# An edge-softmax graph layer: the radial net in pairs of tiles, other prefetches and one combined row load

## What was changed

The radial net works on pairs of tiles: `z1` and `z2` fill one bank each with 512 columns, `radial` makes two products of 512 columns in the two halves of the array's rows, and they run up to three pairs ahead. `rads`, `hotT`, `hot` have four buffers and are made two tiles at a time. `hotT` is one comparison on VectorE and no longer two ScalarE passes; the ones column of `wval` comes out of the product on VectorE, as `vals` holds ones. The weights and relative places of four items are one row load from `edge_rows`; stores cover two tiles; the loads of `attr` run seven tiles ahead. The softmax's small products lie in spare columns of `rad_ps`, and several waits are gone. The condition on the load of a destination block is the same as before.

```diff
-LAG = 28
+LAG = 30
...
+    edge_rows = dram("edge_rows", (NI, ROW_W))
...
-            rel_bc = tb("rel_bc", [P, U, TE], bf16)
-            ea_bc = tb("ea_bc", [P, U, TE])
+            rows_bc = tb("rows_bc", [P, 2, 4, ROW_W])
...
+                def load_attr(g, j, attr_v):
+                    t = G * g + j
+                    u = t % UA
+                    items = steer_to(g, j)
+                    if t >= UA and t % 2 == 0:
+                        need(sp, s_z1, (t - UA) // 2 + 1)
+                    rows = slice(2 * RAD * (j % 2), 2 * RAD * (j % 2 + 1))
+                    for i, (c, b) in enumerate(items):
+                        sp.dma_start(attr[rows, 2 * (u // 2) + i], attr_v[bass.ds(c, 1)].rearrange("o f e -> (o f) e")).then_inc(s_attr[u // 2], 16)
+                    to_come[t] = [b for c, b in items]
+                def load(g, j):
                     t = G * g + j
                     u = j % U
...
+                    k = t // 2
                     need(sp, s_D, t - U + 1)
-                    for i, (c, b) in enumerate(items):
+                    for i, b in enumerate(to_come.pop(t)):
                         rows = msg_dst[bass.ds(b, 1)].rearrange("o p c -> p (o c)")
                         slot = win[:, u, i].rearrange("p n c -> p (n c)").bitcast(f32)
                         if t < U:
-                            sp.dma_start(slot, rows).then_inc(s_win[u], 16)
+                            sp.dma_start(slot, rows).then_inc(s_rows[k % 2], 16)
                         else:
-                            sp.dma_start(slot, rows, cond=(b != held[u, i])).then_inc(s_win[u], 16)
+                            sp.dma_start(slot, rows, cond=(b != held[u, i])).then_inc(s_rows[k % 2], 16)
                         held[u, i] = b
...
+                    if t % 2 == 0:
+                        need(sp, s_rads, k - 1)
+                        sp.dma_start(rows_bc[:, k % 2].rearrange("p i w -> p (i w)"),
+                                     edge_rows.rearrange("(k i) w -> k (i w)", i=4)[bass.ds(k, 1), :].broadcast_to((P, 4 * ROW_W))).then_inc(s_rows[k % 2], 16)
...
+                def prepare_hotT(g, j):
+                    t = G * g + j
+                    k = t // 2
+                    dve.wait_ge(s_rows[k % 2], 80 * (k // 2) + 80)
+                    dve.tensor_scalar(hotT[:, j % 4:j % 4 + 2].rearrange("p n (i e) -> p (n i) e", i=2), rows_bc[:, k % 2, :, 0:REL_W].bitcast(bf16),
+                                      row_number[:, :], None, ALU.is_equal).then_inc(s_hotT, 1)
                 def scale_rad(g, j):
                     t = G * g + j
...
+                    k = t // 2
+                    dve.wait_ge(s_rad, k + 1)
+                    dve.scalar_tensor_tensor(rads[:, j % 4:j % 4 + 2].rearrange("p n (i e) -> p (n i) e", i=2),
+                                             rad_ps[:, :, :].rearrange("p n (i e) -> p (n i) e", i=2), b3[:, :],
+                                             rows_bc[:, k % 2, :, REL_W:ROW_W], ALU.add, ALU.mult).then_inc(s_rads, 1)
+                def mark(g, j):
+                    a = G * g + j
+                    u = j % 4
+                    if a + LAG - 2 >= NTILE:
+                        need(dve, s_agg, a - 2)
+                    dve.tensor_tensor(hot[:, u:u + 2].rearrange("p n s q -> p (n s) q"), iota_row[:, :].unsqueeze(1).broadcast_to((P, 2 * SUB, P)),
+                                      rel_tab[:, bass.ds(SUB * a, 2 * SUB)].unsqueeze(2).broadcast_to((P, 2 * SUB, P)), ALU.is_equal).then_inc(s_hot, 1)
                 def weigh(g, j):
                     a = G * g + j
...
+                    u = j % 4
+                    if a + LAG - 1 >= NTILE:
+                        need(dve, s_agg, a - 2)
+                        if j == 0:
+                            dve.wait_ge(s_wT, g + 1)
+                    slot = G * (g % 2) + j
+                    for n in range(2):
+                        at = 32 * ((j + n) % 4) + H * (j // 4)
+                        last = dve.tensor_tensor(wval[:, u + n], vals[:, slot + n],
+                                                 wT[:, :, at:at + H].unsqueeze(3).broadcast_to((P, SUB, H, HV)), ALU.mult)
+                    last.then_inc(s_wv, 1)
                 def accumulate(g, j):
...
                 def step(g, j):
                     t = G * g + j
-                    q = j % 2
                     if there(t):
                         dve.wait_ge(s_xT, t + 1)
...
+                        dve.tensor_tensor(msgT[:, j % 2], xT_ps[:, :], rads[:, j % 4], ALU.mult).then_inc(s_msg, 1)
+                    if group(g - 1) and j == 14:
+                        soft(g - 1, j)
                     if there(t - LAG):
                         accumulate(*later(g, j, -LAG))
-                    if group(g - 1):
+                    if j % 2 == 0:
+                        if there(t) and there(t + 2):
+                            prepare_hotT(*later(g, j, 2))
+                        if there(t + 2 - LAG):
+                            mark(*later(g, j, 2 - LAG))
+                    elif there(t + 1 - LAG):
+                        weigh(*later(g, j, 1 - LAG))
+                    if group(g - 1) and j != 14:
                         soft(g - 1, j)
                     if there(t):
-                        dve.wait_ge(s_a, t + 1)
                         dve.wait_ge(s_sil, t + 1)
                         dve.scalar_tensor_tensor(sil[:, j % 8], a_ps[:, :], 0.25, sil[:, j % 8], ALU.mult, ALU.add).then_inc(s_al, 1)
-                        if there(t + 1):
+                        if j % 2 and there(t + 1):
                             scale_rad(*later(g, j, 1))
+                dve.memset(vals[:, :, :, :, AH], 1.0)
                 dve.memset(run[:, R - 1, 1], 0.0)
                 dve.memset(carry[:, :], -BIG).then_inc(s_clear, 1)
                 dve.wait_ge(s_clear, 1)
+                prepare_hotT(0, 0)
                 scale_rad(0, 0)
                 stream(dve, step)
             @block.scalar
             def _(act):
...
+                def first(k):
+                    act.wait_ge(s_z1, k + 1)
+                    act.activation(h1[:, :, :, :].rearrange("p i r e -> p r i e"), z_ps[:, 0, :].rearrange("p (r i e) -> p r i e", r=2, i=2),
+                                   ACT.Silu, bias=b1[:, :]).then_inc(s_h1, 1)
+                def second(k):
+                    act.wait_ge(s_z2, k + 1)
+                    act.activation(h2[:, :], z_ps[:, 1, :], ACT.Silu, bias=b2[:, :]).then_inc(s_h2, 1)
...
+                    if there(t - 1):
+                        copy_values(*later(g, j, -1))
+                    if there(t) and j % 2 == 0:
+                        k = t // 2
+                        if k + 1 < NPAIR:
+                            second(k + 1)
+                        if k + 2 < NPAIR:
...
             def _(pe):
-                def z1(g, j):
+                def z1(k):
+                    u = k % (UA // 2)
+                    pe.wait_ge(s_attr[u], 64 * (k // (UA // 2)) + 64)
+                    for r in range(2):
+                        last = pe.matmul(z_ps[:, 0, CE * r:CE * (r + 1)], lhsT=w1[:, r], rhs=attr[:, 2 * u:2 * u + 2].rearrange("p i e -> p (i e)"),
+                                         start=True, stop=True)
+                    last.then_inc(s_z1, 1)
+                def z2(k):
+                    pe.matmul(z_ps[:, 1, :], lhsT=w2[:, :], rhs=h1[:, :, :, :].rearrange("p i r e -> p (i r e)"), start=True, stop=True).then_inc(s_z2, 1)
+                def radial(k):
+                    for n in range(2):
+                        rows = slice(FC * n, FC * (n + 1))
+                        last = pe.matmul(rad_ps[:, n, :], lhsT=w3[rows, :], rhs=h2[rows, :], start=True, stop=True, tile_position=(FC * n, 0))
+                    last.then_inc(s_rad, 1)
+                def dst_part(g, j):
                     t = G * g + j
...
+                    if j % 2 == 0:
+                        pe.wait_ge(s_hotT, t // 2 + 1)
                     for i in range(2):
                         cols = slice(CE * i, CE * (i + 1))
                         for n in range(PARTS):
-                            last = pe.matmul(xT_ps[:, cols], lhsT=win[:, j % U, i, n], rhs=hotT[:, j % 2, cols],
+                            last = pe.matmul(xT_ps[:, cols], lhsT=win[:, j % U, i, n], rhs=hotT[:, j % 4, cols],
                                              start=(i == 0 and n == 0), stop=False, skip_group_check=True)
                     last.then_inc(s_D, 1)
                 def aggregate(g, j):
                     a = G * g + j
...
+                    if j % 2 == 0:
+                        pe.wait_ge(s_wv, a // 2 + 1)
                     for i in range(2):
                         for r in range(2):
                             s = 2 * i + r
-                            last = pe.matmul(rad_ps[:, i, CE:CE + AW], lhsT=hot[:, j % 2, s], rhs=wval[:, j % 2, s].rearrange("p h k -> p (h k)"),
```

(123 more changed lines are left out.)

147 lines of the change are left out of this document (30 added, 117 removed).

## The program it belongs to

```python
# N = 12500 nodes, E = 400000 edges sorted by dst, C = 128, H = 8 heads, AH = VH = 16
h = relu(layernorm(x))
msg_src = h @ w_src + b_src;  msg_dst = h @ w_dst
message = msg_src[src] + msg_dst[dst]
rad = silu(edge_attr_32 @ fc_w1 + fc_b1)          # (E, 32) -> (E, 64)
rad = silu(rad @ fc_w2 + fc_b2) @ fc_w3 + fc_b3   # -> (E, 64) -> (E, 128)
message = (message * edge_weight * rad) @ w_sep + b_sep      # (E, 8, 16 + 16)
alpha, value = message[..., :16], message[..., 16:]
score = einsum(smooth_leaky_relu(alpha), alpha_dot)           # (E, 8)
att = segment_softmax(score, dst)
out = x + segment_sum(value * att, dst) @ w_proj + b_proj
```

## Where the time went without the edit

| what | value |
|---|---|
| time, median of 3 | 6337.02 us |
| the profiled execution's own time | 6339.6 us |
| its span | 6337.8 us |
| TensorE matmul, busy share | 84% |
| VectorE | 63% |
| ScalarE | 50% |
| GpSimd | 58% |
| traffic | 905.74 MB, mean 143 GB/s |
| mean granted TensorE clock | 0.942 |

### One profiled run, no edit

How to read it: one execution, slowest core, us unless ns; L and a number is a source line. 1 busy time by engine, 2 the same in 40 slices (tenths; PEclk the granted TensorE clock), 3 DMA queues, 4 the chain that set the end, 5 groups by cost and what they waited for, 6 DMA issues and landing times. The chain is left out here.

```text
span 6337.8 us, 120739 instructions
## 1 busy us (share of the span) xinstructions
PE 5343.7 (84%) x33155; PEld 4058.3 (64%) x33155; DVE 3968.2 (63%) x7812; ACT 3146.5 (50%) x6435; POOL 3667.7 (58%) x3491
## 2 busy tenths in 40 slices
PE   4578888888888888888888888888888888888885
PEld 3456666666666666666666666666666666666664
DVE  6446666566566666666666666666665666666677
ACT  3455555545455455455555555555554555554541
POOL 2456656556565565556666565665565656655635
PEclk9799999999999999999999999999999999999985
DMA  6544444445455555555555555555555555555544
GB/s 191 147 112 131 125 132 132 128 131 135 132 139 134 137 141 136 141 133 147 144 150 146 144 151 143 146 150 146 152 153 148 159 148 160 159 155 151 156 114 136
DMA packets 949501, 905.74 MB, mean 143 GB/s; under 512 B 174325, under 2 KB 784409, under 8 KB 948512
## 3 DMA queue, kind: packets, MB, share of 16 engines
q1 hardware_dynamic: 818491, 659.02, 37.3%
q0 software_dynamic: 108784, 223.44, 13.8%
q10 hardware_dynamic: 21556, 15.50, 0.9%
HBM read 863.59 MB, written 152.34 MB: 160 GB/s over the span
## 5 line engine op out<-in xcount | busy, mean ns | idle before, releaser
L1047 POOL DMA_INDIRECT gath<-msg_src,idx x3328 | 3524.2, 1059 | 2384.2 <-PE xT_ps L1337 1076.9
L1231 ACT ACTIVATE sil<-a_ps,ba 128x512 f32<-128x512 f32 x832 | 573.3, 689 | 1248.1 <-PE a_ps L1353 733.3
L1297 PE MATMUL rad_ps<-wval,hot 128*128 128x136 f32 x6656 | 1001.1, 297 | 202.8 <-DVE rads L1115 168.9
L1184 ACT ACTIVATE h<-z_ps,b 128x256 f32<-128x256 f32 x832 | 394.7, 474 | 1546.4 <-PE z_ps L1256 993.9
L1353 PE MATMUL a_ps<-msgT,wa 128*128 128x512 f32 x1664 | 928.3, 640 | 191.4 <-DVE msgT L1159 187.1
L1115 DVE SCALAR_TENSOR_TENSOR rads<-rad_ps,b,ea_bc 128x512 f32<-128x512 f32 x832 | 623.4, 749 | 713.8 <-PE rad_ps L1271 366.5
L1159 DVE TENSOR_TENSOR msgT<-xT_ps,rads 128x512 f32<-128x512 f32 x832 | 575.5, 692 | 767.2 <-PE xT_ps L1337 466.4
L1297 PEld LDWEIGHTS rad_ps<-wval,hot 128*128 128x128 f32 x6656 | 897.5, 203 | 247.2 <-DVE rads L1115 202.8
L1271 PE MATMUL rad_ps<-h,w 64*128 64x256 f32 x3328 | 613.1, 447 | 368.4 <-ACT h L1190 218.3
L1358 PEld LDWEIGHTS v_ps<-wv,msgT 128*128 128x128 f32 x6656 | 872.8, 193 | 65.2 <-ACT vals L1204 19.5
L1358 PE MATMUL v_ps<-wv,msgT 128*128 128x128 f32 x6656 | 893.8, 278 | 0.0
(11 more groups left out here) (233 smaller groups left out, 5472.6 us busy)
## 6 DMA issues: line engine op xcount, KB each, us to landing
win<-msg_dst SPq DMA_DIRECT2D x1664, 128.0 KB
ea_bc<-ea_rows SPq DMA_DIRECT2D x832, 256.0 KB
sums<-run SPq DMA_DIRECT2D x832, 136.0 KB
rel_bc<-rel_rows SPq DMA_DIRECT2D x832, 128.0 KB
attr<-in_edge_attr_t SPq DMA_DIRECT2D x1664, 32.0 KB
gath<-msg_src,idx POOLq DMA_INDIRECT x3328
msg_dst<-dst_parts SPq DMA_DIRECT2D x98, 128.0 KB, 1.8
pen_g<-pen_rows SPq DMA_DIRECT2D x208, 32.1 KB
```

Of the source, the lines that this page charges most:

```text
L1047: pool.indirect_dma_start(gath[:, u, s], None, msg_src, bass.IndirectOffsetOnAxis(ap=idx[:, j // 8, at:at + 1], axis=0)).then_inc(s_gath[u ...
L1231: act.activation(sil[:, j % 8], a_ps[:, :], ACT.Silu, bias=ba[:, :]).then_inc(s_sil, 1)
L1297: last = pe.matmul(rad_ps[:, i, CE:CE + AW], lhsT=hot[:, j % 2, s], rhs=wval[:, j % 2, s].rearrange("p h k -> p (h k)"), start=(r == 0), s ...
```

## Measured

The edit cost 1.8% of the run time.

The changed kernel takes 6441.18 us against 6329.04 us of the kernel before on the same chip: a ratio of 1.0177 (95% interval 1.0142 to 1.0212). It is 1.8% slower; 5700 us was forecast.

A forecast was written before the change was run, and what follows sets the result against it. TensorE was taken to bound the long loop: 7.04 us a tile less 0.6 of waits and 0.4 of fills, plus 0.25 for the message, gives 6.3; 832 x 6.3 + 480 = 5720 us. Predicted 5700 us, range 5400 to 6020.

The forecast's parts named there:

- The forecast of 6.3 us a tile: Whole loop: about 6.05 us a tile after the savings, plus 0.25 us of waits for the message, against 7.04 us before.
- The other 0.88 us are waits: TensorE's idle time a tile before four kinds of product; more lead for silu and scaling was to remove 0.6 us.
- Pairing was to save 0.4 us a tile of fills: Three radial layers on TensorE: same columns, half the fills between products; 0.13, 0.3 and 0.35 us a pair saved.
- VectorE was to cost 0.25 us of waits for the message: Lumpy pair-sized VectorE work, 5.2 to 5.3 us a tile, was to delay the message, adding 0.25 us a tile.
- The rival named: VectorE and TensorE run in turns: 5.3 us plus 2 us of waits, 7.3 us a tile, 6550 us; slower chance 0.05.
- the 0.05 given to any slower kernel: Chance the prediction gave to the changed kernel being slower by over 1%; faster by over 1% had 0.90.
- ScalarE is not near the limit: ScalarE loses both hotT passes and was not expected to bound the loop.
- setup and tail stay: Setup, ramp and tail outside the 832 tiles were to stay at 480 us.

## Looking back

### Why the prediction was wrong

The main cause of the measured outcome: the changed kernel takes little work off TensorE and puts VectorE's work in series with it, so that TensorE waits longer for VectorE than it saves. Over tiles 100 to 800 TensorE's work fell from 6.17 to 5.97 us a tile, and its idle time rose from 0.92 to 1.21 us. Practically all of that idle time is now spent on results of VectorE, which is held up in turn by late signals of TensorE (semaphores that step well after the recorded end of the product): in the stretch from 3000 to 4000 us 0.56 us a tile for the message, 0.38 before the third radial product, where the program waits for the accumulation, and 0.28 for the scaled radial weights. The forecast of 6.3 us a tile was 5.76 us of work and 0.53 of idle time; the measured 7.19 us have 0.21 us more of the first and 0.68 more of the second, and 832 times that makes up nearly all of the 741 us between 5700 and 6441.

The same is seen more clearly without the gathers, which blur both kernels. With the source rows gathered for the first four tiles only, the kernel before takes 5257 us and the changed one 5435 us (one run each). TensorE is busy 5.76 us a tile before (1991 of 2000 us at 5.79 us a tile) and 5.69 after (1906 of 2000 at 5.97), so pairing saves 0.07 us; it idles 0.03 us before and 0.28 after, and the latter is a wait for the message in the steps of odd tiles (counted from 0; odd steps below). The difference, 0.19 us over 832 tiles, is 157 of the 177 us.

The chain that sets the pace, followed back wait by wait through 680 tiles with gathers, holds 5.24 us a tile of TensorE's and ScalarE's work before and 4.34 after; VectorE's rose from 0.34 to 1.27, and late signals stayed at 1.46 and 1.47. Without gathers it holds some 5.8 us of TensorE's and ScalarE's work and none of VectorE's before, 4.8 and 1.2 us after. What left the chain on one side came in on the other.

Point by point:

- "The other 0.88 us are waits", of which 0.6 us were counted as gone by giving the silu and the scaling more lead. This is the step that failed first and most. With the gathers taken away, the kernel before has 0.03 us of them left, so nearly all that waiting came with TensorE's own late signals, 0.80 us late on average with gathers and 0.015 without. TensorE's wait for the silu did go, but the wait for the radial weights came to stand before the transposes, that before the third product was now for the accumulation, and the one for the message grew: 1.21 us a tile in place of 0.92.
- Pairing was to save 0.4 us a tile of fills. This term was sized about twice too high: TensorE's work fell by 0.20 us with gathers and by 0.07 without. The three radial groups saved less than the estimate even by themselves: from 3000 to 4000 us, 1.99 us a tile became 1.79 with gathers, and (121.6 + 105.5 + 104.5)/173 = 1.92 us became (97.6 + 94.5 + 86.2)/168 = 1.66 us without. Most of these last 0.26 us came back elsewhere: the product into `a_ps`, now behind a wait, grew from 1.07 to 1.14 us, the products into `v_ps` grew by 0.04 us and those that select the destination rows by 0.03, and the groups overlap less. A group's busy time includes its fill, which overlaps the neighbour's: over tiles 100 to 800 TensorE's groups add up to 1.11 us a tile more than the engine is busy before and to 1.06 us more after, so 0.05 us that the groups count as saved had been hidden anyway. The Trainium skill ("TensorE: Matmul & The Clock Gate", step-by-step, NX overlap) says that "The 128-cycle drain of one matmul overlaps the 128-cycle fill of the next"; the traces without gathers agree in that their groups overlap by these 1.11 and 1.06 us.
- VectorE was to cost 0.25 us of waits for the message at 5.2 to 5.3 us of work. Its work was over-estimated (4.70 us; `hotT` takes 0.39 us a tile and not 0.68) and its cost under-estimated: the wait for the message rose from 0.18 to 0.56 us a tile, and the waits for the accumulation and the scaled weights, 0.66 us together, stood at 0.1 us in the sum. TensorE has all three radial products of a pair in the odd step, VectorE makes `hotT` and `hot` of two tiles in the even one, which is only 4.7 us long, so the odd step's message is late whatever VectorE's average load is. Three partial repairs bear this out. With the first and second layers' products moved to the even step the kernel took 6347 us (the kernel before beside it 6375), 2.1% off its ratio to the kernel before; with the accumulation put behind VectorE's other work it took 6380 (6375), 1.7% off; with `hotT` made on ScalarE again 6333 (6325), 1.6% off. Each gave back part of what it freed at the next wait, no two were run together, and the other parts of the change were not undone one by one.
- The rival named, VectorE and TensorE in turns at 6550 us, points at what happens in the odd steps, and the 0.05 given to any slower kernel was too little. Its sum was not borne out, though: VectorE works 4.70 us a tile and not 5.3, and only 1.27 us of that stand in the chain.
- That ScalarE is not near the limit (30% busy), and that setup and tail stay, held: what lies outside the 832 steps went from 441 to 455 us (480 was forecast).

What stays open: how the gathers hold back TensorE's signals (GpSimd's making of them, or the scattered small transfers), and whether all three repairs together would bring the changed kernel below the one before by more than the 0.4% that moving the radial products reached.

### What to carry to other kernels

Before counting an idle time as a gain, ask whether what released it was late by its own record; the profile marks many such waits "remote". A lead given to one such wait shortens that one (put later, the accumulation waited 0.45 us in place of 1.28 in odd steps), but here most of the lateness came up again at the next wait. Price the pairing of products by the whole engine's busy time, not by the sum of its groups, since fills hide behind neighbours and the other products may get slower. Where two engines hand one item back and forth, balance each step between them; here VectorE was busy for only 65% of the time and still made TensorE wait, as its pair-sized pieces fell in the steps in which TensorE had least to do.

### What the runs showed of the hardware

While GpSimd's indirect gathers run, TensorE's semaphores step 0.80 to 0.85 us late on average, at times over 4 us and several at once (in the changed kernel five of them stepped between 3512.6 and 3512.9 us, among them that of a product whose record ends at 3508.5); they do so 0.015 us late without gathers. The last gather of a tile lands 18 to 20 us before its use on average, so none of it is waiting for data. The gathers cost about 1070 us of 6329 before the change (5257 without) and about 1000 of 6441 after it, at a granted clock of 0.96 with gathers and 0.99 to 1.00 without in the middle of the run. Plain loads of the same 256 KB a tile, issued by SyncE from consecutive rows, cost nothing: 5435.3 against 5434.5 us.

The Trainium skill ("Perfetto Trace Analysis", Tensor Engine Instruction) says that the profiler estimates a product's end, and that PSUM pushes the semaphore once all bytes are acknowledged. The trace agrees that the estimate is good undisturbed (0.015 us), and shows that with gathers about (0.80 to 0.85 us) the recorded end is no guide to when a consumer may start.
